# A cross-attention block whose heads read the turned context back from DRAM, with one transfer per key term, an unrolled TensorE loop and constants set by VectorE

### What is the reference?

```python
def layer0_attention(x, ctx):                # Q = x @ Wq.T; keys and values are ctx itself
    scores = coef * einsum('bsd,bnd->bsn', Q, ctx)
    att = softmax(where(scores < 54th largest of the row, -inf, scores))
    return einsum('bsn,bnd->bsd', att, ctx) @ W_o.T
def layer1_attention(x, ctx, mask):          # 16 heads of 16 features
    q = w8a8_linear(x, wq, bq)
    k = (ctx @ wk.T + bk).reshape(B, L, H, DH)
    v = (ctx @ wv.T + bv).reshape(B, L, H, DH)
    attn = softmax(q k^T / sqrt(DH) + mask)
    return w8a8_linear(attn v, wo, bo)
x = x + layer0_attention(layernorm(x), ctx)
x = x + moe(layernorm(x))                    # the 2 experts of 8 that score highest
x = x + layer1_attention(layernorm(x), ctx, mask)
x = x + gated_ffn(layernorm(x))
```

### What was edited?

- `memory_attention` also stores each turned context `ctxT` (1.48 MB a batch) into a DRAM tensor. ScalarE's next copy into `ctxT` waits for that store; the mask loads move behind the stores in the queue's order.
- `head_attention` loads that tensor into one of two buffers `hctxT` in place of the raw context. The transposes and their copies are gone, the key and value slots move to other units, and the load of a batch waits for the last value slot.
- The output columns of `wkT` (and `bk`) are ordered feature first, head second. Stack rows are ordered feature first, term second, so each key term is one transfer from 128 partitions onto rows six apart: 6 transfers per half instead of 26, none of them a copy of `k_stack`.
- TensorE's loop over the middle batches is written out for inputs without a mask; the other engines keep theirs.
- The constant columns and rows of the head stage are set by VectorE, the rows of ones as pairs in f32; TensorE waits for the first of them only, ScalarE for none.

```diff
@@ -53,7 +53,10 @@
 STACK = TERMS * DH
+KEY_TERMS = (0, 1, 2, 0, 1, 0)
 MAXROWS = PARTS
+TWO_ONES = 1.0 + 16256.0 / 2.0 ** 23
 SUMCOL = DH
@@ -201,6 +205,10 @@
                 act.wait_ge(turned_done, i + 1)
+                if n == "wk":
+                    act.activation(t["wkT"][:].rearrange("p c (k d h) -> p (c k) h d", k=KC, d=DH),
+                                   turned[n][:].rearrange("p c (k h d) -> p (c k) h d", k=KC, d=DH), ACT.Copy).then_inc(copied, 1)
+                    continue
                 act.activation(t[f"{n}T"][:], turned[n][:], ACT.Copy).then_inc(copied, 1)
@@ -410,19 +419,33 @@
+            def store_turned(b):
+                for r in range(2):
+                    sp.wait_ge(tr_free[r], (b + 1) * (TT // 2) + 1)
+                sp.dma_start(ct_dram[b], CT[:]).then_inc(ct_out, 16)
             for u in range(CS):
                 load(u, u)
-                if u >= 2:
-                    sp.wait_ge(m_seen, u - 1)
-                load_mask(u, u)
+                if u < 2:
+                    load_mask(u, u)
+            store_turned(0)
+            store_turned(1)
+            sp.wait_ge(m_seen, 1)
+            load_mask(2, 0)
             with sp.Fori(1, B // CS) as i:
 ...
+                    store_turned(b - 2)
                     sp.wait_ge(pv_full, b - (CS - 1))
                     load(b, u)
-                    sp.wait_ge(m_seen, b - 1)
-                    load_mask(b, u)
+                    sp.wait_ge(m_seen, b - 2)
+                    load_mask(b - 1, u + 1)
+            store_turned(B - 2)
+            sp.wait_ge(m_seen, B - 2)
+            load_mask(B - 1, 1)
+            store_turned(B - 1)
+            sp.wait_ge(ct_out, 16 * B)
@@ -522,7 +545,9 @@
         def _(act):
-            def copy_context(b):
+            def copy_context(b, first=False):
+                if not first:
+                    act.wait_ge(ct_out, 16 * b)
                 for n in range(TT):
@@ -775,7 +800,7 @@
     hi, mid = ([g.sb(f"q_{n}{u}", [S, H, DH], BF16) for u in range(2)] for n in ("hi", "mid"))
-    stackq = [g.sb(f"q_stack{u}", [S, H, TERMS, DH], BF16) for u in range(2)]
+    stackq = [g.sb(f"q_stack{u}", [S, H, DH, TERMS], BF16) for u in range(2)]
     qT = [g.sb(f"q_stackT{u}", [STACK, H, S], BF16) for u in range(2)]
@@ -867,7 +892,7 @@
                         last = pe.transpose(pt[r][0:STACK, h * S:(h + 1) * S],
-                                            stackq[u][:, r * H // 2 + h, :, :].rearrange("s t d -> s (t d)"), t["identb"][0:S, 0:S])
+                                            stackq[u][:, r * H // 2 + h, :, :].rearrange("s d t -> s (d t)"), t["identb"][0:S, 0:S])
                     last.then_inc(st_full, 1)
@@ -913,7 +938,7 @@
                 act.wait_ge(parts, b + 1)
-                act.activation(stackq[u][:, :, 3:5, :], mid[u][:].unsqueeze(2).to_broadcast([S, H, 2, DH]), ACT.Copy).then_inc(copies, 1)
+                act.activation(stackq[u][:, :, :, 3:5], mid[u][:].unsqueeze(3).to_broadcast([S, H, DH, 2]), ACT.Copy).then_inc(copies, 1)
@@ -968,7 +993,7 @@
                     stand_alone(pool, g.passed)
-                    pool.tensor_copy(stackq[u][:, :, 0:3, :], hi[u][:].unsqueeze(2).to_broadcast([S, H, 3, DH])).then_inc(hi_copies, 1)
+                    pool.tensor_copy(stackq[u][:, :, :, 0:3], hi[u][:].unsqueeze(3).to_broadcast([S, H, DH, 3])).then_inc(hi_copies, 1)
@@ -1035,7 +1060,7 @@
                 else:
-                    dve.tensor_tensor(stackq[u][:, :, TERMS - 1, :], res[:].rearrange(heads, h=H), mid[u][:],
+                    dve.tensor_tensor(stackq[u][:, :, :, TERMS - 1], res[:].rearrange(heads, h=H), mid[u][:],
                                       ALU.subtract).then_inc(parts, 1)
@@ -1092,13 +1117,12 @@
     PAIRS = B // 2
-    ctx, mask = w["ctx_2048"], w["mask_BxSxS2_ff0"]
+    mask = w["mask_BxSxS2_ff0"]
     HH = H // 2
 ...
     LP = CHUNKS * P
-    C = g.sb("hctx", [P, CHUNKS, D])
-    CT = g.sb("hctxT", [P, KC, LP])
+    CT = [g.sb(f"hctxT{u}", [P, KC, LP]) for u in range(2)]
     kparts = g.sb("k_parts", [P, PARTS, KC, L], BF16)
@@ -1148,13 +1169,13 @@
         SIDES[v] = [maxes.pop(0) for _ in range(left // (end - v))] + SIDES[v]
-    for x, v in zip(KEYS, (4, 6, 8, 10, 12, 13)):
+    for x, v in zip(KEYS, (1, 3, 5, 7, 9, 11)):
         SIDES[v].insert(0, x)
 ...
     for s, x in enumerate(VALS):
-        SIDES[CHUNKS + 2 * s + 2].append(x)
-    START = TURN + KEYS + VALS
+        SIDES[min(CHUNKS + 2 * s + 3, UNITS)].append(x)
+    START = KEYS + VALS
     for step, v in enumerate(OUT_UNITS):
@@ -1201,8 +1222,10 @@
         def _(sp):
-            def load_ctx(b):
-                load_context(sp, C, ctx, b, c_in)
+            def load_turned(b, u, first=False):
+                if not first:
+                    sp.wait_ge(c_in, 16 * b)
+                sp.dma_start(CT[u][:, :, 0:L], ct_dram[b]).then_inc(c_in, 16)
@@ -1219,20 +1242,14 @@
                 sp.wait_ge(split_done, b * len(KB) + (k + 1) * len(BLOCKS) + 2)
-                for h in range(HP):
-                    for p in range(PARTS):
-                        sp.dma_start(KS[u][p * DH:(p + 1) * DH, k * HP + h, :],
-                                     kparts[h * DH:(h + 1) * DH, p, k, :]).then_inc(k_in[k], 16)
-                sp.wait_ge(k_in[k], (b + 1) * 16 * PARTS * HP)
                 heads = slice(k * HP, (k + 1) * HP)
-                sp.dma_start(KS[u][3 * DH:5 * DH, heads, :], KS[u][0:2 * DH, heads, :]).then_inc(kk_in[k], 16)
-                sp.dma_start(KS[u][5 * DH:6 * DH, heads, :], KS[u][0:DH, heads, :]).then_inc(kk_in[k], 16)
-            def turned(order, base):
-                for i in behind(order, "turn"):
-                    filled(sp, base, i)
-                    stand_alone(sp, g.passed)
+                for place, p in enumerate(KEY_TERMS):
+                    sp.dma_start(KS[u][place:STACK:TERMS, heads, :], kparts[:, p, k, :]).then_inc(k_in[k], 16)
+            def valued(order, base):
+                filled(sp, base, order.index(VALS[-1]))
+                stand_alone(sp, g.passed)
@@ -1249,8 +1266,8 @@
                 if context:
-                    turned(FRONT, base_of(b + 1))
-                    load_ctx(b + 3)
+                    valued(FRONT, base_of(b))
+                    load_turned(b + 3, 1 - u)
                 if prev:
@@ -1262,17 +1279,15 @@
             def program(masked):
-                sp.wait_ge(consts, 1)
-                load_ctx(0)
+                load_turned(0, 0, True)
                 load_mask(0, 0, masked)
 ...
                     load_rows(0, 0, f)
-                turned(START, 0)
-                load_ctx(1)
+                load_turned(1, 1)
                 for k in range(KC):
                     stack_keys(0, 0, k)
-                turned(FRONT, base_of(0))
-                load_ctx(2)
+                valued(START, 0)
+                load_turned(2, 0)
                 load_rows(1, 1, 0)
@@ -1308,27 +1323,18 @@
                     return
-                if kind == "turn":
+                if kind == "keys":
                     if s == 0:
-                        pe.wait_ge(c_in, (f + ahead + 1) * 32)
-                    for j in (2 * s, 2 * s + 1):
-                        for k in range(KC):
-                            c = k * D + (j % 2) * P
-                            last = pe.transpose(r[:, c:c + P], C[:, j, k * P:(k + 1) * P], t["ident"][:])
-                elif kind == "keys":
-                    if s == 0:
-                        for z in behind(order, "turn"):
-                            read(pe, base, z)
+                        pe.wait_ge(c_in, (f + ahead + 1) * 16)
                     k, n = KB[s]
 ...
                     for kk in range(KC):
-                        last = pe.matmul(r[:, 0:m], t["wkT"][:, kk, k * P:(k + 1) * P], CT[:, kk, c:c + m],
+                        last = pe.matmul(r[:, 0:m], t["wkT"][:, kk, k * P:(k + 1) * P], CT[1 - u if ahead else u][:, kk, c:c + m],
                                          start=(kk == 0), stop=(kk == KC - 1))
 ...
                         for kk in range(KC):
-                            last = pe.matmul(r[:, (j % 2) * D:(j % 2 + 1) * D], CT[:, kk, j * P:(j + 1) * P], t["wvT"][:, kk, :],
+                            last = pe.matmul(r[:, (j % 2) * D:(j % 2 + 1) * D], CT[1 - u if ahead else u][:, kk, j * P:(j + 1) * P], t["wvT"][:, kk, :],
                                              start=(kk == 0), stop=(kk == KC - 1))
@@ -1337,7 +1343,7 @@
                         pe.wait_ge(q_in[half], (f + 1) * 16)
-                        pe.wait_ge(kk_in[half], (f + 1) * 32)
+                        pe.wait_ge(k_in[half], (f + 1) * 16 * TERMS)
                     h, n = MS[s]
@@ -1428,6 +1434,7 @@
             def program(masked):
+                pe.wait_ge(consts, 2)
                 for i in range(len(START)):
@@ -1437,10 +1444,14 @@
                 batch(1, 1, masked, True, FRONT, base_of(2))
```

(67 more changed lines are left out.)

### What does the profiler show before the change?

How to read it: one execution, slowest core, us unless ns; L and a number is a source line. 1 busy time by engine, 2 the same in 40 slices (tenths; PEclk the granted TensorE clock), 3 DMA queues, 4 the chain that set the end, 5 groups by cost and what they waited for, 6 DMA issues and landing times. The chain is left out here.

```text
span 3521.0 us, 83809 instructions
## 1 busy us (share of the span) xinstructions
PE 3051.8 (87%) x30125; PEld 2078.9 (59%) x30125; DVE 2005.4 (57%) x5791; ACT 1753.2 (50%) x2779; POOL 615.7 (17%) x661
## 2 busy tenths in 40 slices
PE   4789788967999964999999999999999999999527
PEld 3566566654666642566666666666666666666314
DVE  3577877761434340656565655565555556556366
ACT  2444344422334332465555656565656565555438
POOL 0000000000000015323231313232222323231000
PEclk6999899967999986999999999999999999999769
DMA  2423223301001112655455545554555555454211
GB/s 59 135 96 114 93 93 99 111 7 51 24 29 30 30 53 57 128 106 121 94 116 102 119 99 118 102 120 100 114 106 102 120 102 118 94 119 85 58 38 38
DMA packets 108429, 307.97 MB, mean 87 GB/s; under 512 B 32252, under 2 KB 65032, under 8 KB 96904
## 3 DMA queue, kind: packets, MB, share of 16 engines
q1 hardware_dynamic: 108168, 303.96, 37.0%
HBM read 142.22 MB, written 19.66 MB: 46 GB/s over the span
## 5 line engine op out<-in xcount | busy, mean ns | idle before, releaser
L1581 DVE TENSOR_REDUCE block_max<-front 100x1 f32<-100x512 f32 (+1 forms) x1536 | 940.2, 653 | 806.7 <-PE front L1343 806.3
L1499 ACT ACTIVATE probs<-hs 128x800 f32<-128x800 f32 (+1 forms) x768 | 618.9, 835 | 116.1 <-PE hs L1379 114.2
L1343 PE MATMUL front<-k_stack,hq_stack 96*100 96x512 bf16 (+1 forms) x1536 | 520.3, 382 | 40.2 <-DMA k_stack<-k_stack 23.9
L1379 PEld LDWEIGHTS hs<-hq_stack,k_stack 99*128 99x128 bf16 x6144 | 361.5, 99 | 128.4 <-issue 39.2
L1558 POOL TENSOR_TENSOR k_rest<-k_rest,k_parts 128x512 f32<-128x512 f32 (+1 forms) x192 | 211.3, 1101 | 1287.0 <-ACT k_parts L1480 1280.2
L1379 PE MATMUL hs<-hq_stack,k_stack 99*128 99x100 bf16 x6144 | 406.7, 208 | 31.6 <-issue 30.0
L1331 PE MATMUL front<-wvT,hctxT 128*128 128x256 f32 x1536 | 382.1, 392 | 4.3 <-ACT k_rest L1478 3.3
L1326 PE MATMUL front<-hctxT,wkT 128*128 128x512 f32 (+1 forms) x768 | 353.9, 584 | 2.0 <-ACT hctxT L1467 0.8
L1395 PE MATMUL hacc<-probs,values 128*17 128x100 f32 x12288 | 348.3, 251 | 6.8 <-ACT probs L1499 6.1
L1395 PEld LDWEIGHTS hacc<-probs,values 128*17 128x17 f32 x12288 | 247.8, 97 | 156.0 <-issue 131.3
L1484 ACT ACTIVATE values<-front 128x512 f32<-128x512 f32 x192 | 114.6, 597 | 420.0 <-PE front L1331 420.0
(11 more groups left out here) (269 smaller groups left out, 3558.7 us busy)
## 6 DMA issues: line engine op xcount, KB each, us to landing
k_stack<-k_parts SPq DMA_DIRECT2D x1536, 45.1 KB, 2.1
k_stack<-k_stack SPq DMA_DIRECT2D x64, 722.0 KB, 5.5
ctx<-in_ctx_dram SPq DMA_DIRECT2D x32, 1408.0 KB
hctx<-in_ctx_dram SPq DMA_DIRECT2D x32, 1408.0 KB
k_stack<-k_stack SPq DMA_DIRECT2D x64, 361.0 KB, 8.5
mask<-in_mask_BxSxS_ff_dram SPq DMA_DIRECT2D x32, 564.1 KB
q_stacks<-q_stackT SPq DMA_DIRECT2D x32, 300.0 KB, 2.6
hq_stack<-q_stacks SPq DMA_DIRECT2D x64, 150.0 KB, 2.6
```

Of the source, the lines that this page charges most:

```text
L1343: last = pe.matmul(r[0:S, 0:m], QS[u][0:STACK, h, :], KS[u][0:STACK, h, c:c + m], start=True, stop=not masked)
L1379: last = pe.matmul(dst, KSF[u][:, c:c + P], QS[u][:, f * HH + h, :], start=True, stop=not masked)
L1499: act.activation(pr[v % PRS][0:WIDTH[j], :, :], sc[v % 2][0:WIDTH[j], :, 0:HQ * S], ACT.Exp).then_inc(e_done, 1)
L1581: dve.tensor_reduce(bmax[:, h, n:n + 1], r[0:S, 0:BLOCKS[n][1]], AX.X, ALU.max).then_inc(free[i % RING], 1)
```

### What were the times without the change?

| what | us |
|---|---|
| median of 3 runs | 3513.67 (3511.9 to 3519.31) |
| the profiled execution, its own time | 3522.79 |
| its span | 3521.0 |
| TensorE busy in the span | 3051.8 (87%) |
| VectorE busy | 2005.4 (57%) |
| ScalarE busy | 1753.2 (50%) |
| GpSimd busy | 615.7 (17%) |

### Faster or slower?

Faster: a run takes 2.7% less time than it did.

| | before | after |
|---|---|---|
| median | 3512.78 us (3508.67 to 3519.31) | 3418.70 us (3414.33 to 3419.34) |
| span of the profiled execution | 3521.0 us | 3417.5 us |
| TensorE busy | 3051.8 us (87%) | 2946.6 us (86%) |
| VectorE busy | 2005.4 us (57%) | 2056.1 us (60%) |

The ratio is 0.9728 (95% interval 0.9711 to 0.9745): faster by 94 us, where 168 us were forecast. The time lies above the range given.

The account below looks back on a forecast made before the run. TensorE was taken to bound the head stage. Savings of 122 (transposes), 30.0 (loop) and 34 us (start), together 186, less 18 given back (8 stores and strided writes, 10 ring), made 168 us: 3346 us, range 3305 to 3410.

Parts of the forecast that it names:

- The step that failed: Head stage: where units hold row maxima without turning, TensorE may meet VectorE's reductions in the ring; 10 us given back.
- The loop's pauses: Head stage: gaps put down to issue, taken for the loop's turn, 30.0 us in 12 waits, vanish when written out.
- The transposes: Head stage: context transposes leave TensorE, 24 a batch in 31 batches at 0.164 us each, saving 122 us.
- The start of the stage: Head stage's start: first keys need only the loaded context and no longer wait for GpSimd's rows of ones; 34 us saved.
- The stores in the memory stage and the strided writes: Memory stage's store of 7 us a batch mostly hides; 8 us given back for it and the stacks' strided writes.
- The strongest way to the other side: Memory stage: store lands too late for ScalarE's next copy, 6 us more in 32 turns, 192 us, ending about 3520 us.

### Why was the prediction wrong about the size?

**The main cause: where the key slots stand, against VectorE's busiest moments.** The change was forecast to save 168 us and saved 94 (3512.8 to 3418.7 us). TensorE bounds the head stage. Its order for a batch is 24 units, and its other work is threaded between row maxima, which VectorE must reduce before one of three PSUM banks is free again. A key slot, four matmuls that compute one block of the next batch's keys, is part of that other work. Behind the maxima of unit 12 VectorE has five small steps of 1.7 us together, and around unit 9 the output of an earlier batch. Before the change key slots of 1.6 to 2 us stood in units 10, 12 and 13, and TensorE worked through them. The change moved the key slots to units 1 to 11, and TensorE stood for 1.56 us in each batch, waiting for VectorE. With all else as changed, moving the last two key slots from units 9 and 11 to 10 and 13 gave 3339.5 us (ratio to before 0.9507, 0.9491 to 0.9523), 79 us less than the change itself. That is more than the whole of what was missing.

**The step that failed** is the term of the sum that allowed 10 us for TensorE meeting VectorE's reductions in the ring of three banks. In the head stage the new places cost 77 us: 56.31 us a batch, against 53.81 us with the key slots in their old units, times 31. The allowance spoke of the units that lose their turning (0 to 2) and not of the key slots that the diff also moves. The first are harmless: with the old places for keys and values units 0 to 3 have neither turning nor keys, and the kernel took 3348.5 us with no wait over 0.5 us for VectorE. That TensorE was 97.6% busy and VectorE 59% said nothing about this; what counts is whether TensorE has other work in the 2 us in which VectorE reduces nothing.

Of the 2.50 us that the places cost in a batch, TensorE's idle time is 1.77 us (2.91 against 1.14, by its idle shares from 1500 to 3000 us). A further part is clock. In the kernel after, eight of the 28 waits of 1.5 to 1.6 us from 1490 to 3100 us are followed by half clock. In one of them (clock, DMA share and GB/s last):

```profile
2253.00:2254.00 1.00, 0.40 (x1) 0.16 (x1) 1.00 (x3) 0.00 (x0) 0.00 (x0) 0.81 1.06 211
2254.00:2255.00 1.00, 1.00 (x25) 0.89 (x28) 1.00 (x3) 0.00 (x0) 0.00 (x0) 0.50 1.05 248
2255.00:2256.00 1.00, 1.00 (x23) 0.96 (x16) 0.24 (x1) 0.00 (x0) 0.00 (x0) 0.50 1.02 202
2256.00:2257.00 1.00, 1.00 (x13) 0.83 (x11) 0.00 (x0) 0.67 (x1) 0.00 (x0) 0.50 1.11 214
```

From such a wait to the next it is 59.0 us, and 57.8 us where the clock stays full, so the half clock costs 1.2 us in eight of 28 batches, some 0.35 us a batch. With the key slots in their old units no window of 10 us from 1500 to 3100 us has a granted clock under 0.99. What the remaining 0.4 us are stays open.

**The loop's pauses (30 us forecast, about 45 measured).** The sum took only the waits put down to issue. With the loop written out in the kernel before and nothing else changed it took 3468.7 us against 3513.4. Here too the missing part is the clock. After a pause of 3.67 us at 2041.9 the kernel before shows:

```profile
2046.00:2047.00 1.00, 0.98 (x8) 0.54 (x5) 0.67 (x2) 0.84 (x1) 0.00 (x0) 0.89 0.38 77
2047.00:2048.00 1.00, 0.93 (x5) 0.92 (x6) 0.62 (x2) 0.60 (x1) 0.00 (x0) 0.50 0.24 49
```

It has 13 pauses at turns, 31.5 us together. Half clock follows ten of them and loses some 1.7 us each time, so the pauses cost some 48 us in all; between the two profiled executions the head batches differ by 49 us. In the changed kernel the same loop costs 80 us (3498.8 against 3418.7 us), since the pause was longer, 3.4 us on average against 2.4, and the half clock behind it cost 2.4 us a turn on average. The Trainium skill, "TensorE: Matmul & The Clock Gate", section "HAM oscillation — how this bites in real kernels", describes waits between bursts after which the next work starts at half clock; the traces agree, with 0.50 behind ten of the 13 pauses at the loop's turn.

**The transposes (122 us forecast).** From the kernel before with its loop written out to the changed kernel with the old key places the batch falls from 56.80 to 53.81 us, 93 us in 31 batches. This step also holds the fewer transfers per stack and the second buffer, which no run took alone. TensorE's busy time falls by 3.55 us a batch, where 3.93 were forecast from 0.164 us a transpose. New idle time of 0.56 us is the rest: without turning TensorE waits 0.38 us for the copy of `hoT` and 0.5 us for the maxima ahead of the rows made from them.

**The start of the stage (34 us forecast, 47 measured).** The first keys came 34 us earlier, counted from the stage's start, as forecast. Not forecast was that the first row maximum no longer waits 14.64 us for two transfers one behind the other, but 1.56 us for one.

**The stores in the memory stage and the strided writes (8 us forecast).** The stores cost nothing: the memory attention ends at 764.8 us, against 766.0, with the DMA at 185 in place of 110 GB/s from 500 to 600 us. A store landed in 5.8 us (median; 7 us were estimated), and ScalarE waited for one of the 32 only, 9.7 us. The experts took 7.7 us more. There VectorE's write of the last term takes 1.02 us where it took 0.43, ScalarE's copy of the middle part 1.05 instead of 0.62, GpSimd's 1.05 instead of 0.83; that these make up the 7.7 us was not tested alone, but every run with the new stacks has a stretch of 403.8 or 403.9 us from the first to the last copy of the turned stacks, and both with the old ones 396.3 us.

**The sum with the measured terms**, in differences over 31 batches: loop -48.8, transposes -92.7, places +77.4, together -64.1 us; with -46.6 at the start, +7.7 in the experts and -0.5 elsewhere that is -103.5, which is the difference of the two spans. It closes by construction, as each term is the step from one kernel to the next, so it sizes the terms and proves none of them. The medians differ by 94 us, because the profiled execution of before lay some 10 us above its median. Without the places the terms come to 181 us, against 178 forecast (186 less the 8 for the stores and the strided writes). That they meet is luck: the loop and the start gave 19 and 13 us more than forecast, and the transposes 29 us less. So the 3343.0 us with the key slots in their old units, close to the 3346 us forecast, do not confirm the forecast's single terms. The strongest way to the other side, a store that lands too late, did not happen; by its own terms it would have ended at about 3530 us and not 3520 (3346 less the 8 us allowed, plus 192).

### What carries over to other kernels?

When a diff moves slots in a software pipeline, price the moves and not only the work that leaves: list the moments at which the engine that frees the ring does something else, and see what the bounding engine has to do in just those. Two slots moved by one and two units were worth 79 us here, nearly as much as the whole change. A pause of TensorE can cost half clock behind it on top of its length, so read the granted clock in windows of 1 or 2 us around each pause before taking the wait column as the price.

### What did the runs show of the hardware?

- A turn of TensorE's loop over some 1,500 matmuls left it without instructions for 1.5 to 3.7 us before the change, and up to 4.5 us when it was kept in the changed kernel. The DMA share during 13 of the pauses was 0.15 to 0.26 before the change and 1.03 to 1.06 in the changed kernel, where the pauses were longer on average (3.4 against 2.4 us). That the busy DMA engines lengthen them is a guess, not tested; a pause of 3.67 us also came at a share of 0.25.
- VectorE's subtraction of 100x8 elements takes 0.17 us, and 0.87 us while GpSimd runs a subtraction of its own (from 2020.56 to 2021.54 us in the kernel after); it ended at 2021.56 us, as GpSimd's did. So 0.7 of the 1.7 us of the five steps is this. The casts of 100x8 took 0.69 and 0.54 us in the same way in the kernel before, against 0.18 us alone, and ended at 2015.09 and 2015.87 as GpSimd's instructions ended at 2015.05 and 2015.83. The Trainium skill, "SBUF — State Buffer", section "Who interferes with whom", says that a VectorE instruction with two SBUF inputs contends with a GpSimd instruction that reads SBUF; the trace agrees, 0.87 against 0.17 us.
- TensorE waits of only 1.5 to 1.6 us were followed by half clock (1.2 in place of 2.4 GHz) in 8 of 28 batches, and by full clock in the others. With the last key slot in unit 12, waits of 0.94 and 1.32 us in each batch were followed by half clock in none from 1500 to 3100 us.
